# A fused decoder layer on eight cores: another PSUM bank for late key features, another order of two groups, and other places for constant products

### What does this kernel compute?

```python
def reference(x, ctx_1024, ...):
    x = x + attn(layernorm(x), Wqkv_w, Wqkv_b, proj, out_w, out_b)
    x = x + xattn(layernorm(x), ctx_1024, ctx_1024, ...)     # gated mLSTM, 4 heads
    x = x + ffn(layernorm(x), Wg, bg, W1, b1, W2, b2)        # 8 experts, all computed
    return x

def attn(x, ...):                                            # H = 16, DH = 16, M = 24
    ...
    q_prime, q_ls = _sb_features(q, proj, is_query=True)
    k_prime, k_ls = _sb_features(k, proj, is_query=False)
    global_scale = q_ls + k_ls
    global_out_cumsum = einsum('bhnm,bhnm->bhn', q_prime, cumsum(k_prime, axis=-2))
    kv = cumsum(k_prime[..., :, :, None] * v[..., :, None, :], axis=-3)
    global_out = einsum('bhlm,bhlmd->bhld', q_prime, kv)
    mask = _local_mask(l)                                    # j <= i and j >= i - 128
    g_scores = einsum('bhmd,bhnd->bhmn', q_prime, k_prime) * SCALE + mask
    global_qk = where(g_scores <= 0, 0.0, g_scores)
    l_scores = einsum('bhmd,bhnd->bhmn', q, k) * SCALE + mask
    QK_lse = logsumexp(l_scores, axis=-1, keepdims=True)
    g_log_norm = log(clip(global_out_cumsum[..., None] - sum(global_qk, -1), 1e-24)) + global_scale
    log_norm = logaddexp(QK_lse, g_log_norm)
    g_prime_scale = exp(global_scale - log_norm)
    local_score = softmax(l_scores - log_norm, axis=-1) - global_qk * g_prime_scale
    out = einsum('bhmn,bhnd->bhmd', local_score, v) + global_out * g_prime_scale
    return transpose(out, (0, 2, 1, 3)).reshape(b, l, dm) @ out_w.T + out_b
```

### Which lines change?

The transposes of the key features of chunks 2 and 3 (`kfT`) write bank C0 in place of E; query features stay in E. At step 0 of chunks 2 and 3 the far keys (`kv`) are issued ahead of the transposes of the output (`oT`) and, in chunk 3, of `x2T`. Two groups of `pT` are opened early: `begin` of `pT(1, 1)` comes at step 0 of chunk 1 and that of `pT(3, 5)` at the start of step 7 of chunk 3, where its transposes follow later in the same step. Fillers: 6 in `pT(1, 1)`, 8 in `pT(3, 5)` and none in `sg(3, 7)` any more, which had 6; 5 in `x3T(1)` and 6 in `up(0)`, whose `begin` moves ahead of its waits for the weights and for `x3T`.

```diff
--- before.py
+++ after.py
@@ -45,6 +45,8 @@
 CTX_STEPS = (0, 1, 4, 5)
 STEPS = HP + 3
 AHEAD = 2
+
+OPENED = {(1, 0): (1, 1), (NT - 1, HP - 1): (NT - 1, HP - 3)}
 LN2_STEP = 6
 
 GATE_STEP, LOG_STEP, SCAN_STEP, FLOOR_STEP = 2, 3, 4, 6
@@ -157,22 +159,25 @@
                 if d + 1 < NT:
                     scored.append((("s", d + 1, u), "A%d" % (u % 2)))
                 scored.append((("sg", d, u), "B%d" % (u % 2)))
-            turned = [(("pT", c, s - 2), "C%d" % (s % 2))] if 2 <= s < HP + 2 else []
+            turned = [(("pT", c, s - 2), "C%d" % (s % 2))] if 2 <= s < HP + 2 and (c, s - 2) not in OPENED.values() else []
+            if (c, s) in OPENED:
+                d, u = OPENED[c, s]
+                g.append((("pT", d, u), "C%d" % (u % 2)))
             if s == 4:
                 turned.insert(0, (("pv", c), "D"))
             g.extend(scored + turned if s < HP else turned + scored)
+            if s == 0 and c >= 2:
+                g.append((("kv", c), "E"))
             if s == 0 and c:
                 g.append((("oT", c - 1), "D"))
             if last and s == 0:
                 g.extend([(("x2T", 0), "A0"), (("x2T", 1), "A1")])
-            if s == 0 and c >= 2:
-                g.append((("kv", c), "E"))
             if s == AHEAD and c >= 2:
                 g.append((("st", c), "E"))
             if c == 0 and s in CTX_STEPS:
                 g.append((("cxT", CTX_STEPS.index(s)), "E"))
             if s >= HP:
-                g.extend(((("qfT", "kfT")[w], d), "E") for d, w in features_of_step(c, s))
+                g.extend(((("qfT", "kfT")[w], d), ("E", "C0")[w]) for d, w in features_of_step(c, s))
             if s == 4 and c:
                 g.append((("cT", c - 1), "E"))
             if s == 5 and c:
@@ -239,8 +244,8 @@
 
 
 
-FILLERS = {("x1T", 0): 5, ("s", 1, 0): 8, ("sg", 0, 0): 10, ("s", 2, 0): 8, ("sg", 1, 0): 6, ("sg", 2, 0): 6, ("sg", NT - 1, HP - 1): 6, ("pT", NT - 1, HP - 1): 8,
-           ("x2T", NT - 2): 16, ("x2T", NT - 1): 16, ("x3T", 0): 28, ("rowT", 1): 13, ("x3T", 2): 13}
+FILLERS = {("x1T", 0): 5, ("s", 1, 0): 8, ("sg", 0, 0): 10, ("s", 2, 0): 8, ("sg", 1, 0): 6, ("sg", 2, 0): 6, ("pT", 1, 1): 6, ("pT", NT - 1, HP - 3): 8, ("pT", NT - 1, HP - 1): 8,
+           ("x2T", NT - 2): 16, ("x2T", NT - 1): 16, ("x3T", 0): 28, ("x3T", 1): 5, ("up", 0): 6, ("rowT", 1): 13, ("x3T", 2): 13}
 
 CONSTS_READY = 8
 
@@ -1587,7 +1592,7 @@
                 end(ins, "sg", c, u)
 
             def turn_probs(c, u):
-                dst = begin("pT", c, u)
+                dst = bank("pT", c, u) if (c, u) in OPENED.values() else begin("pT", c, u)
                 pe.wait_ge(p_ready, c * HP + u + 1)
                 for i in range(2):
                     for k in range(slots(c)):
@@ -1781,12 +1786,12 @@
 
                 u, j = FFN_STEPS[n]
                 e, first, chunks = UNITS[u]
+                dst = begin("up", n)
                 if j == 0:
                     for c in range(KC):
                         pe.wait_ge(*split_done(e, c))
                     for t in range(first, first + chunks):
                         wait_evac(pe, "x3T", t)
-                dst = begin("up", n)
                 tokens = slice(first * P, (first + chunks) * P)
                 prods = [(c, s, w) for c in range(KC) for s, w in ((0, 0), (1, 0), (0, 1))]
                 for k, o in hidden_chunks(n):
@@ -1876,6 +1881,8 @@
             for c in range(NT):
                 last = c == NT - 1
                 for s in range(STEPS):
+                    if (c, s) in OPENED:
+                        begin("pT", *OPENED[c, s])
                     if s < HP:
                         all_scores(c, s)
                     if s >= 4 and s % 2 == 0:
@@ -1884,13 +1891,13 @@
                         turn_probs(c, s - 2)
                     if s >= HP:
                         all_scores(c, s)
+                    if s == 0 and c >= 2:
+                        far_keys(c)
                     if s == 0 and c:
                         turn_out(c - 1)
                     if last and s == 0:
                         turn_x2(0)
                         turn_x2(1)
-                    if s == 0 and c >= 2:
-                        far_keys(c)
                     if s == AHEAD and c >= 2:
                         far_queries(c)
                     if c == 0 and s in CTX_STEPS:
```

### What did one profiled run look like?

How to read it: one execution, slowest core, us unless ns; L and a number is a source line. 1 busy time by engine, 2 the same in 40 slices (tenths; PEclk the granted TensorE clock), 3 DMA queues, 4 the chain that set the end, 5 groups by cost and what they waited for, 6 DMA issues and landing times.

```text
span 389.7 us, 6432 instructions; the slowest of 8 cores (381.6 to 389.7 us)
## 1 busy us (share of the span) xinstructions
PE 356.4 (91%) x2355; PEld 303.0 (78%) x2355; DVE 228.9 (59%) x498; ACT 206.6 (53%) x455; POOL 95.6 (25%) x134
## 2 busy tenths in 40 slices
PE   6986769789797879988999999999999999999996
PEld 4574657676675658877999899989899898988985
DVE  5588963587676682686566445564644626464423
ACT  4535765465664434314834446765666656566432
POOL 8512832065265352753721000000000000000000
PEclk9999995969999988998999999999999999999999
DMA  6485997574579110321210001533140423300001
GB/s 137 69 190 155 206 202 174 121 183 121 145 200 240 60 56 2 102 62 54 59 51 3 2 0 56 153 118 108 57 152 11 140 77 108 109 1 2 1 2 54
DMA packets 30737, 36.42 MB, mean 93 GB/s; under 512 B 7401, under 2 KB 26097, under 8 KB 30706
## 3 DMA queue, kind: packets, MB, share of 16 engines
q1 hardware_dynamic: 29872, 34.96, 34.6%
q10 hardware_dynamic: 834, 1.05, 1.0%
HBM read 29.19 MB, written 6.82 MB: 92 GB/s over the span
## 4 chain that ended last, share of the span: by engine, by line
PE 68%; DVE 11%; DMA 6%; ACT 4%; SPq 4%; issue 3%; POOL 3%; POOLq 0%; DVEq 0%
PE bankA L1794 10%; PE bankB L1814 7%; PE bankB L1794 7%; PE bankC L1814 6%; PE bankC L1794 6%; PE bankE L1814 4%; PE bankD L1814 4%; DMA split<-f_dram 3%; PE bankC L1595 2%; DMA split<-qk_dram 2%; PE bankD L1705 2%; DMA f_dram<-split 2%; PE bankD L1606 1%; PE bankB L1518 1%; PE bankE L1560 1%
## 5 line engine op out<-in xcount | busy, mean ns | idle before, releaser
L1468 DVE TENSOR_TENSOR hidr<-kf,hidr 128x512 fp32r<-128x512 f32 x64 | 44.9, 701 | 86.9 <-ACT kf L1022 86.8
L759 POOL TENSOR_TENSOR E<-E,GP 128x512 f32<-128x512 f32 (+1 forms) x32 | 37.3, 1170 | 57.7 <-DVE GP L1177 57.4
L1794 PE MATMUL bankA<-qkhl,split 128*128 128x512 f32 (+1 forms) x192 | 44.0, 367 | 0.0
L1020 ACT ACTIVATE hidr<-bankA,b1p 128x512 fp32r<-128x512 f32 (+1 forms) x32 | 20.3, 635 | 37.3 <-PE bankA L1794 37.3
L992 ACT ACTIVATE GP<-bankC 128x512 f32<-128x512 f32 (+1 forms) x32 | 17.5, 546 | 33.6 <-PE bankC L1595 33.4
L1794 PEld LDWEIGHTS bankA<-qkhl,split 128*128 128x128 f32 x192 | 31.3, 189 | 4.9 <-issue 0.3
L1814 PEld LDWEIGHTS bankB<-split,hidr 128*128 128x128 f32 x240 | 32.0, 189 | 3.4 <-DVE hidr L1468 1.4
L1814 PE MATMUL bankB<-split,hidr 128*128 128x256 f32 x240 | 33.9, 282 | 0.7 <-DVE hidr L1468 0.7
L1814 PE MATMUL bankC<-split,hidr 128*128 128x256 f32 x240 | 33.9, 282 | 0.0
L1814 PEld LDWEIGHTS bankC<-split,hidr 128*128 128x128 f32 x240 | 31.0, 191 | 0.1
L1794 PE MATMUL bankB<-qkhl,split 128*128 128x256 f32 (+1 forms) x144 | 29.8, 351 | 1.1 <-DVE qkhl L1308 1.1
(11 more groups left out here) (320 smaller groups left out, 740.5 us busy)
## 6 DMA issues: line engine op xcount, KB each, us to landing
wraw<-in_w SPq DMA_DIRECT2D x16, 512.0 KB, 3.8
f_dram<-split SPq DMA_DIRECT2D x16, 256.0 KB, 5.1
split<-f_dram SPq DMA_DIRECT2D x16, 256.0 KB, 4.3
qk_tm<-in_w SPq DMA_DIRECT2D x8, 512.0 KB, 3.4
wqkv_sb<-in_w SPq DMA_DIRECT2D x8, 512.0 KB, 3.9
split<-qk_dram SPq DMA_DIRECT2D x16, 128.0 KB, 3.6
split<-f_dram SPq DMA_DIRECT2D x16, 128.0 KB, 4.6
qk_dram<-qkhl SPq DMA_DIRECT2D x2, 512.0 KB, 4.5
```

The lines of the kernel that those rows point to most:

```text
L759: nc.gpsimd.tensor_tensor(e, e, GW[:, u % 2, :, 0:slots(c), :], ALU.add).then_inc(p_ready, 1)
L1020: nc.scalar.activation(hidr[:, n % RING, 0, i * w:(i + 1) * w], bank("up", n)[:, i * w:(i + 1) * w], ACT.Relu, bias=b1p[:, e, k:k + 1])
L1468: nc.vector.tensor_tensor(hidr[:, n % RING, 1, :], hid[:, n % RING, :], hidr[:, n % RING, 0, :].bitcast(F32), ALU.subtract).then_inc(hid_s ...
L1794: ins = nc.tensor.matmul(dst[:, o:o + chunks * P], w1p[e % 2][w][:, c, k * P:(k + 1) * P], x3[s][:, c, tokens], start=m == 0, stop=m == le ...
```

### How long did it take before?

| what | value |
|---|---|
| median of 3 runs | 391.74 us (385.52 to 391.88) |
| profiled execution | 391.6 us, span of its slowest core 389.7 us |
| spans of the eight cores | 381.6 to 389.7 us |
| TensorE busy | 356.4 us, 91% of the span |
| VectorE, ScalarE, GpSimd busy | 228.9, 206.6, 95.6 us |
| mean granted TensorE clock, by core | 0.956 to 0.978 |
| granted clock in 60:80, 80:100, 140:160, 160:180 us | 0.76, 0.87, 0.83, 0.93 |

### Did it help?

The kernel now needs 0.61% less time.

The changed kernel takes 387.74 us (median of 20 runs), the kernel before 391.15 us (20 runs beside them). Their ratio is 0.9939, 95% interval 0.9911 to 0.9967: 0.6% faster. All ratios and mean spans here are taken over the fast runs alone (three of the 20 runs of the changed kernel took 407 to 417 us, with a lower clock on one die), so this is not the quotient of the two medians, which is 0.9913. In the profiled execution (388.2 us) the slowest core spans 386.5 us (389.7 before), and the eight cores 380.3 to 386.5 us (381.6 to 389.7).

The account below looks back on a forecast made before the run. TensorE was taken to be bound by waits for evacuations and the halved clock after them; 2.0 + 0.8 + 0.5 + 0.7 = 4.0 us, from 391.7 to 387.7 us, 8 times in 10 between 383.0 and 391.8 us.

Parts of the forecast that it names:

- the bank of the key features: Late chunks: key feature transposes in C0 lose waits of 1.13 and 0.84 us behind the query features; counted 2.0 us.
- the second of the two gains: Late chunks: an earlier second store starts the 9.85 us load earlier, for which TensorE waits at 122.08; wait 0.84 us.
- Far keys first: At 125.22 us: far keys, 1.90 us of ready work, fill the output transposes' 0.80 us wait for ScalarE; 0.8 us.
- The clock after the first chunk: From 80 to 82 us: fillers in the wait ahead probably keep the clock up, but softmax engines set the pace; 0.5 us.
- The clock near 146 us: From 146 to 148 us: one wait filled, a later GpSimd wait grows; about 2 us if clock holds, counted 0.7.
- The late constant products: Before the experts: fillers fit a 1.14 us wait or delay the second transpose; a faster first product pays; 0.
- The chunk changes: Work of the chunks: key features 2.0 us, far keys 0.8 us and the clock from 80 to 82 us 0.5 us.
- the two clock terms behind them: After the chunk changes: clock from 146 to 148 us, counted 0.7 us, and fillers before the experts, counted 0.
- The bad outcome that I had named: Load of 9.85 us stays DMA-bound, clock falls elsewhere, late fillers cost their length; about 393 us, no chance given.

### Why was the prediction right about the time and wrong in some of its steps?

**The main cause** of the gain is the bank of the key features. The kernel before with the key features of chunks 2 and 3 in C0, and nothing else, has a ratio of 0.9946 to the kernel before (0.9903 to 0.9988) and a mean core span 3.0 us shorter; the full change has a ratio of 0.9939; the full change with the key features back in E has 0.9993 (0.9950 to 1.0036). In E their transposes could not start until VectorE had subtracted the query features out of the same bank. They are in TensorE's queue ahead of the next chunk's work, and with the 1.13 and 0.84 us of waiting gone, all behind them moved forward. I counted 2.0 us for the two; the stretches that hold the transposes became 1.3 and 1.0 us shorter on the median core, and the one between them another 0.8 us with the bank alone, by the clock. I had the second of the two gains come by way of the store and the load of the features, a load of 9.85 us for which TensorE waited at 122.08 us. That step rested on the slowest core: it waited 0.97 us there, and the other seven cores of the kernel before did not wait for the load at all. They gained their 1.0 us without it. In the changed kernel again one core of eight waits for the load, 1.46 us. The Trainium skill, PSUM — Partial Sum Buffer, section "PSUM bank collisions raise a hardware error", says that the hardware does not make one engine wait for another at a bank, and that software must keep them apart. By that rule the wait could not just be left out, only avoided by another bank; no run here tried it without.

**Far keys first**, which were to fill the wait of the output transposes, counted at 0.8 us: 0.46 us came. The stretch from the projection of chunk 1 to the x gates went from 17.94 to 17.48 us, was 17.47 to 17.63 us in every kernel with this part, and 17.95 us with the bank change alone. No run took this part out by itself. The output transposes do not wait any more, but behind them the gate product now waits 0.26 us for ScalarE's copy. The mechanism was right, the size was too large.

**The clock after the first chunk**, which constant products in an early opened bank were to keep up, counted at 0.5 us: the stretch from `s(2,2)` to the projection of chunk 0 went from 8.95 to 7.58 us. Some 0.8 of these 1.4 us come with the bank of the key features alone (8.11 us); the six constant products are worth 0.5 us on top of it, and 0.8 us were lost when they alone were taken out (8.42 us). The direction was right and the size near.

**The clock near 146 us**, where the bank of `pT(3, 5)` was opened early for eight constant products, counted as a chance of a third to win 2 us: the first step that failed. It lost 1.6 us. I had seen that a later wait, for GpSimd, would grow, and gave that no cost. The row that I started from was of the slowest core, where the clock was 0.50; six of eight cores had full clock there and nothing to win. Putting the constant products earlier made that wait 1.74 us in place of 0.8 us, and the stretch behind it went from 7.9 to 9.5 us on the median core, with a low clock on all eight cores. With that opening undone it was 7.9 us again, with a low clock on one of eight. The wait does not decide it alone: with the key features back in E and the same wait of 1.75 us, the clock was low there on three cores of eight. Why the whole change brings it down on all eight is open.

**The late constant products**, five ahead of the second transpose of `x3T` and six ahead of the first expert product, counted at 0: the second step that failed. The two stretches from the first x gate product of the second half to `down(0)` lost 1.9 us, 0.6 of it by delaying a transpose, which I saw, and 1.3 us by the clock, which I took for a gain. In the kernel before, the low clock lay on the first expert product and on constant products behind it, ahead of transposes that depend on ScalarE, so it cost little: 9.16 us from `up(0)` to `down(0)` with it and 8.72 on the two cores without it. The new ones kept the clock up there; TensorE then waited 1.16 us and had the low clock on work on which the rest depends, 1.90 us for a product that takes 1.13. With them taken out the stretches were back at 8.9 and 9.1 us, and the ratio was 0.9901 (0.9868 to 0.9934). The 1.3 us are not theirs alone: with them in and the opening of `pT(3, 5)` taken out, the last stretch took 8.84 us on the median core, and the ratio was 0.9908 (0.9859 to 0.9956). With both out it was 0.9906, on four runs. On most cores the loss needs the two together, and what ties them is not shown.

So the forecast of 387.7 us, a gain of 4.0, was met by luck. The gain was 3.4 us between the medians and 2.4 us by the ratio. The chunk changes gave 4.1 us on the median core where the terms for them say 3.3, the two clock terms behind them took 3.5 us where I had counted a gain of 0.7, and 0.6 us are left. The rest is in what the metric sees, the slowest core, and in scatter. The slowest core had low clock in the profile of before where most cores had none, and gained 3.2 us from one profile to the other, the median core 2.3, of which 1.5 us arose ahead of all that was changed. The bad outcome that I had named, about 393 us, came true in part: the load did not hold the gain back, with one core of eight waiting for it before and after, but the clock did fall elsewhere and the late constant products did cost their length.

### What carries over to other kernels?

When two groups of products that could run one behind the other share a PSUM bank, the second waits for the evacuation of the first: look in the waits for a matmul that is released by its own bank's reader, and give it a bank whose last use lies further back. Before filling a wait with useless products, ask where the low clock lies now and what it costs there; on work that ends in a wait anyway it can be nearly free (some 0.4 us here), and keeping the clock up there can bring it down on work that counts (1.3 us here). And read a clock row on all cores: a low clock on the slowest core may be the reason why it is the slowest, not a property of the kernel.

### What did the runs show of the hardware?

- Waits of only 1 to 2 us, with busy stretches between them, can go before a granted clock of 0.50 (1.2 GHz), which holds through busy work before it is 1.00 (2.4 GHz) again. On core 5 of the changed kernel, waiting 1.74 us for GpSimd (windows: stretch, busy us of each engine, granted clock, DMA share, GB/s):

```profile
132.00:134.00 2.00, 0.89 (x8) 0.72 (x8) 1.93 (x6) 0.19 (x1) 1.20 (x2) 1.00 0.47 129
134.00:136.00 2.00, 1.99 (x24) 1.45 (x24) 0.58 (x3) 0.40 (x1) 2.00 (x2) 0.73 0.33 133
136.00:138.00 2.00, 2.00 (x8) 1.82 (x7) 0.00 (x0) 1.22 (x3) 1.40 (x4) 0.50 0.00 0
138.00:140.00 2.00, 2.00 (x13) 1.94 (x13) 0.56 (x1) 0.11 (x1) 0.12 (x1) 0.92 0.00 0
```

  The clock is still full in the slice in which TensorE is idle (0.89 of 2 us busy) and low in the next ones, in which it is busy. On how the two go together the Trainium skill has "the default state is throttled, and activity releases the throttle" (TensorE: Matmul & The Clock Gate, section "What's actually happening"), and the trace agrees, with 0.50 rising to 0.92 under steady work. The rise, too, comes only after two slices of busy work.
- The same wait does not always bring the clock down. In the changed kernel with the key features back in E, TensorE waits 1.75 us for GpSimd on every core. The clock holds on five cores, as on core 0, and falls on three, as on core 5:

```profile
136.00:138.00 2.00, 0.77 (x7) 0.60 (x7) 1.93 (x7) 0.07 (x1) 1.19 (x2) 1.00 0.41 109
138.00:140.00 2.00, 1.89 (x27) 1.46 (x27) 0.71 (x3) 0.52 (x1) 2.00 (x2) 1.00 0.38 154
```

```profile
136.00:138.00 2.00, 0.40 (x3) 0.19 (x2) 1.93 (x5) 0.00 (x0) 2.00 (x1) 1.00 0.02 8
138.00:140.00 2.00, 1.86 (x10) 1.51 (x10) 1.71 (x5) 0.60 (x1) 1.20 (x2) 0.57 0.79 254
```

- A low clock in one place goes with one in another, some 40 us later. In the four kernels with the late constant products, on 16 of the 17 cores with a low clock between `rowT(0)` and the last output transposes, and on 2 of the 15 without it, a low clock came on the mLSTM products behind `rowT(1)`. Why the first sets up the second was not settled.
- Where the clock holds, cores agree to 0.03 us over 11 us of work (from the projection of chunk 0 to the key features of chunk 3: 11.04 to 11.07 us on all eight cores of the changed kernel). In the seven stretches of the traces the scatter between cores is nearly all low clock and waits for loads, so times between two instructions, over all cores, resolve 0.1 us where the total of a run scatters by several.
